# Identity products on TensorE in the waits ahead of three feed-forwards and one attention of a four-layer gated network

### Which function is being tuned?

```python
x = x + tanh(g_xattn[0]) * L0_xattn(ctx, layernorm(x), ...)     # 8 heads
x = x + tanh(g_ffn[0])   * L0_ffn(layernorm(x), ...)            # 8 experts, top 2
x = x + tanh(g_xattn[1]) * L1_xattn(layernorm(x), ctx, ...)     # depooling
x = x + tanh(g_ffn[1])   * L1_ffn(layernorm(x), ...)            # 16 routed, 2 shared experts
x = x + tanh(g_xattn[2]) * L2_xattn(layernorm(x), ctx, ...)     # 16 heads of 64
x = x + tanh(g_ffn[2])   * L2_ffn(layernorm(x), ...)            # only the chosen tokens of each sequence
x = x + tanh(g_xattn[3]) * L3_xattn(ctx, layernorm(x), b, len)  # 16 heads of 8
x = x + tanh(g_ffn[3])   * L3_ffn(layernorm(x), ...)            # 128 -> 512 -> 128
return x

def L2_ffn(x, ...):
    weights = (x @ router_w)[..., 0] + router_b[0]
    topv, topi = top_k(weights, 64 of 512 in the original, 16 of 128 here)
    x_sel = x[bidx, sel_idx]                       # 15 kept tokens a sequence
    q, kk, v = rope(rmsnorm(x_sel) @ wq), rope(... @ wk), ... @ wv
    x1 = x_sel + softmax(q kk / sqrt(hd) + m_sel) v @ wo
    x2 = x1 + gelu(rmsnorm(x1) @ w1) @ w2
    out = zeros.at[bidx, sel_idx].set(x2 * w_sel)
    return out + x * (1 - sel_mask)

def L3_xattn(memory, query, b, seq_len):
    logits = Q Kh / sqrt(8) + b + mask(seq_len)    # 16 heads, 128 x 128
    return softmax(logits) Vh
```

### What was edited?

`idle_products` puts `count` products of the 128 x 128 identity with itself, repeated four times (128 x 512, f32), into a PSUM bank. No instruction reads them, and each bank is overwritten by the kernel's own work later. They wait for no semaphore of their own and signal none. They stand in TensorE's stream at seven places: ahead of the first wait of `middle_layers`' head (3), ahead of the router's transpose in `layer2_ffn` (4), behind it (3), behind the scores (5), behind the attention's output projection (4), ahead of the first row of `layer3_attention` (6), and behind the folded weights in `layer3_ffn` (3): 28 products.

```diff
@@ middle_layers, TensorE
+                idle_products(nc, K, K.T[:, 1, :], 3)
                 pe.wait_ge(prepared, 3)
                 rows(0)
                 gate(0)
@@ layer2_ffn, TensorE
                 pe.wait_ge(K.w_loaded[5], K.w_count[5])
                 pe.wait_ge(loaded, 32)
+                idle_products(nc, K, K.J[:, 0, :], 4)
                 pe.wait_ge(event["router"], 1)
                 nc.tensor.transpose(K.S[0:NB, 0, 0:P], wr[:, :], ident[:, :]).then_inc(event["router_turned"], 1)
+                idle_products(nc, K, K.J[:, 0, :], 3)
                 pe.wait_ge(event["places"], 1)
...
                     if g % 2:
                         m.then_inc(event["scores"], 1)
+                idle_products(nc, K, K.J[:, 1, :], 5)
                 pe.wait_ge(event["blocked_v"], 8)
...
                 m.then_inc(event["attn_projected"], 1)
+                idle_products(nc, K, K.T[:, 0, :], 4)
                 pe.wait_ge(event["x1n"], 1)
...
+def idle_products(nc, K, bank, count):
+
+    for _ in range(count):
+        nc.tensor.matmul(bank, K.w["ident"][:, :], bc(K.w["ident"][:, :].unsqueeze(1), [P, 4, P]), start=True, stop=True)
+
@@ layer3_attention, TensorE
+                idle_products(nc, K, K.T[:, 0, :], 6)
                 turn_x(0)
                 score(0)
                 turn_x(1)
```

### What did one profiled run look like?

How to read it: one execution, slowest core, us unless ns; L and a number is a source line. 1 busy time by engine, 2 the same in 40 slices (tenths; PEclk the granted TensorE clock), 3 DMA queues, 4 the chain that set the end, 5 groups by cost and what they waited for, 6 DMA issues and landing times. The chain is left out here.

```text
span 1517.1 us, 28941 instructions
## 1 busy us (share of the span) xinstructions
PE 1344.9 (89%) x11139; PEld 999.9 (66%) x11139; DVE 1077.6 (71%) x2357; ACT 702.0 (46%) x1099; POOL 568.7 (37%) x588
## 2 busy tenths in 40 slices
PE   2999979999899799999999999999666499899788
PEld 2666647777566578888888788878554255555456
DVE  5677757777788478888888888876463667777632
ACT  0666633445333144444444444444344166666534
POOL 2444437443333423344444445444300333433221
PEclk9999989999999899999999999999776599999989
DMA  6332204331232201000000011100000000000001
GB/s 189 86 131 80 72 1 168 113 113 57 61 82 60 71 5 39 22 24 23 22 22 22 35 36 36 39 9 1 8 3 1 11 10 10 12 10 10 2 21 35
DMA packets 58840, 66.52 MB, mean 44 GB/s; under 512 B 8474, under 2 KB 46084, under 8 KB 58452
## 3 DMA queue, kind: packets, MB, share of 16 engines
q1 hardware_dynamic: 57440, 64.18, 14.1%
q10 hardware_dynamic: 1268, 0.53, 0.1%
HBM read 62.09 MB, written 2.49 MB: 43 GB/s over the span
## 5 line engine op out<-in xcount | busy, mean ns | idle before, releaser
L2192 POOL TENSOR_TENSOR l_exp<-l_exp,l_rec 128x1024 f32<-128x1024 f32 x64 | 121.4, 1898 | 319.6 <-DVE l_rec L2007 319.6
L1866 PE MATMUL J<-l_ctxT,w_wkv 128*128 128x128 f32 x1024 | 124.8, 281 | 8.4 <-DMA l_ctxT<-in_ctxT 8.4
L1866 PEld LDWEIGHTS J<-l_ctxT,w_wkv 128*128 128x128 f32 x1024 | 118.8, 194 | 12.3 <-issue 8.5
L1879 PE MATMUL J<-w_wkv,l_ctxT 128*128 128x512 f32 x256 | 120.6, 593 | 0.0
L2005 DVE TENSOR_REDUCE l_rec<-l_exp 128x8 f32<-128x1032 f32 x64 | 78.6, 1228 | 48.0 <-ACT l_exp L2135 48.0
L1991 DVE TENSOR_REDUCE l_top<-S 128x8 f32<-128x1024 f32 x64 | 78.0, 1219 | 31.4 <-PE S L1906 31.0
L2924 ACT COPY l_expT<-T 128x1024 f32<-128x1024 f32 x64 | 64.8, 1012 | 61.1 <-PE T L2823 61.1
L2823 PE MATMUL T<-w_ident,l_exp 128*128 128x128 f32 x512 | 70.9, 283 | 23.5 <-ACT l_exp L2919 23.5
L2130 ACT COPY l_qT<-J 128x512 f32<-128x512 f32 x64 | 37.5, 586 | 113.7 <-PE J L1894 113.7
L2823 PEld LDWEIGHTS T<-w_ident,l_exp 128*128 128x128 f32 x512 | 58.6, 145 | 47.2 <-ACT l_exp L2919 47.2
L2121 ACT ACTIVATE l_kT<-J,l_neg_nullk 128x512 f32<-128x512 f32 x64 | 43.5, 680 | 92.1 <-PE J L1866 92.1
(11 more groups left out here) (459 smaller groups left out, 3472.9 us busy)
## 6 DMA issues: line engine op xcount, KB each, us to landing
m_spread<-m_kept SPq DMA_DIRECT2D x32, 512.0 KB, 5.6
l_ctxT<-in_ctxT SPq DMA_DIRECT2D x64, 128.0 KB, 2.9
m_spread<-m_kept SPq DMA_DIRECT2D x32, 256.0 KB, 4.7
l_fold_w<-in_up_w SPq DMA_DIRECT2D x9, 512.0 KB, 4.0
l_fold_w<-in_down_w SPq DMA_DIRECT2D x9, 512.0 KB, 3.8
ctx<-in_ctx SPq DMA_DIRECT2D x8, 512.0 KB, 5.0
x<-in_x SPq DMA_DIRECT2D x4, 512.0 KB, 7.4
l_mask_bc<-in_mask_BxS_fk SPq DMA_DIRECT2D x4, 512.0 KB, 5.9
```

The source lines that it names most:

```text
L1866: m = nc.tensor.matmul(K.J[:, i, t * P:(t + 1) * P], K.w["wkv2"][:, j, f:f + P], ctxT[:, b % 4, j, :], start=(j == 0), stop=(j == 1))
L1879: m = nc.tensor.matmul(K.J[:, 0, :], ctxT[:, b % 4, j, :], K.w["wkv2"][:, j, f:f + 512], start=(j == 0), stop=(j == 1))
L2192: nc.gpsimd.tensor_tensor(exp[:, s, :, 0:P], exp[:, s, :, 0:P], bc(rec[:, s, :].unsqueeze(2), [P, NT, P]), ALU.mult)\
```

### How fast was the old version?

| what | value |
|---|---|
| measured, median of 3 (lowest to highest) | 1516.73 us (1515.98 to 1518.34) |
| the profiled execution's own time, and its span | 1518.9 us, 1517.1 us |
| mean granted clock of TensorE | 0.952 |
| busy share: PE, DVE, ACT, POOL | 89%, 71%, 46%, 37% |
| granted clock in 210 to 220, 220 to 230, 230 to 240 us (head of `middle_layers`) | 0.62, 0.50, 0.86 |
| granted clock in 1090 to 1100, 1100 to 1110, 1110 to 1120, 1120 to 1140 (head of `layer2_ffn`) | 0.50, 0.50, 0.65, 1.00 |
| granted clock in 1140 to 1150, 1150 to 1160, 1160 to 1170, 1170 to 1180 (its later part) | 0.71, 0.50, 0.59, 1.00 |
| granted clock in 1190 to 1200, 1200 to 1210, 1210 to 1220, 1220 to 1230 (head of `layer3_attention`) | 0.50, 0.50, 0.53, 1.00 |
| granted clock in 1430 to 1440, 1440 to 1450, 1450 to 1460 (head of `layer3_ffn`) | 0.89, 0.50, 0.93 |
| TensorE idle ahead of the first product of `middle_layers` (L1105, at 219.28 us; first DVE instruction of the block at 215.78) | 5.47 us |
| TensorE idle ahead of the probabilities' transposes (L2443, at 1144.28), and ahead of L2460 (at 1161.32) | 5.25 us, 4.36 us |

### What happened to the run time?

About level: a run takes 0.28% less time than it did.

The kernel with the 28 products took 1513.82 us (median of 20 runs, 1504.92 to 1520.78) beside 1518.03 us (20 runs, 1515.98 to 1519.65) for the kernel before: a ratio of 0.9972, with an interval of 0.9959 to 0.9985. That is 4 us less where 15 were forecast. The spread between the 20 runs of each program grew from 3.7 to 15.9 us (when the kernel before was timed again beside the experiments, it spread by 8.2 us over 34 runs). The profiled execution of after took 1512.0 us with a span of 1510.2 us and a mean granted clock of 0.969.

What follows compares the result with a forecast made beforehand. The prediction took chains through several engines as the bound, with TensorE's links at the 0.50 clock after idle stretches. Its terms (minus 5, minus 7.5, minus 1.5, minus 2, plus 1) summed to minus 15: 1502 us, range 1493 to 1511.

Steps and rivals of the forecast that it cites:

- The attention of layer 3: Layer 3's attention: six products end 2 us behind the first row, about three and a half slow units give back 7: net minus 5.
- The five products behind the scores: Layer 2's feed-forward: five fit in 5.25 us; if the clock stays high, line 2451 falls from 7.02 us to 3.5.
- The four products ahead of the normalised rows: Layer 2's feed-forward, behind the projection: four fit in 4.36 us; small links and first expansion fall by 4 together.
- The head of that block: Layer 2's feed-forward head: four products end some 3 us late, the spread and gathering give back 4 to 5: minus 1.5.
- The two other heads: Middle layers' head: 2 us overrun, links give back 4, minus 2; last feed-forward: transposes pushed 2.5 to 3 us, plus 1.
- The other side: All places: the clock doesn't rise during the products, overruns stand as loss, about 1530 us; slower by over 0.2%: 0.06.

### Why was the prediction wrong?

The direction was right and the size was not: 1502 us and 15 less were forecast, with 1493 to 1511 as the range, and 4 less were measured (1513.82 against 1518.03, ratio 0.9972). The step that failed is the one that the large terms shared: that a clock raised by the products, or held by them, would stay high for the work behind them. In the attention of layer 3, behind the scores of layer 2's feed-forward and in the head of the middle layers it fell to 0.50 again behind idle times of 0.8 to 1.7 us, left open between the products and that work or within it. So the main cause of the measured outcome is that only the feed-forward of layer 2 kept anything that can be measured of what its products did: with its 16 products alone the kernel measured 0.9973 (0.9961 to 0.9984) of before, the whole change's gain, and in the traces that block took 72.0 us instead of 76.5.

- **The attention of layer 3, forecast minus 5.** The prediction let the six products start so late that they would end some 2 us behind the first row, with no gap left. In the trace they started 8.7 us ahead of the row and ended ahead of it. So they delayed nothing, but TensorE then idled 1.65 us for the row and 0.77 for the keys, the clock fell from 1.00 to 0.50 during the first score, and the units ran as slowly as before; the attention took 241.0 us against 241.2, and its six products alone measured 0.9991 (0.9979 to 1.0002). The size of the term, 5 us, was right for a clock that holds: with 9 products ahead and one behind the first row's transpose, and none elsewhere, no idle time is left ahead of the first score. The clock stayed at 1.00, the first score took 1.13 us instead of 1.78, the attention took 234.3 us, and the kernel measured 0.9967 (0.9954 to 0.998), 5 us less. Six products ahead and four more between the first steps, with the 1.65 us left open, measured 1.0003 (0.9988 to 1.0019). So the open gap goes with the fall, but it isn't certain that the gap alone makes it: two of the twelve runs of that last kernel took 1512.6 and 1512.7 us, as if the clock had held, and the kernel that held it had a longer stretch of products too (9.5 us ahead of the row, not 7).
- **The five products behind the scores, forecast minus 3.5 and more.** They fitted into their wait (4.56 us), and the transposes of the probabilities behind them got faster (0.63 and 0.66 us for 1.08 and 1.11). But the 16-column product of the probabilities with the values took 6.52 us and, in the run with this block's products alone, 7.02 as before, not 3.5. Behind the five stand idle times of 0.76 and 1.23 us. Without the five the block's other products measured 0.9966 (0.9952 to 0.9981), no smaller a gain than with them. That it is the idle time here too is argued from the attention's run, and was not tried. Of the 7.5 us that the prediction gave to everything behind the scores in this block, the trace of the changed kernel shows 3.7.
- **The four products ahead of the normalised rows.** This step held in the traces: the first product of the small feed-forward, the expansion, fell from 6.18 to 3.89 us and its transposes from 1.12 to 0.66; here the transposes follow the last product at once. Alone, though, the four measured 0.9993 (0.9982 to 1.0003), with runs in two groups some 4 us apart, so that neither their 2 us nor no gain is excluded.
- **The head of that block, forecast minus 1.5 with an overrun of 3 us.** In the run with this block's products alone the overrun was 1.9 us and was hidden, since VectorE was at other work until 1105.09 us anyway. The seven products of the head alone measured 1.0007 (0.9993 to 1.0021). Their trace shows the failed step again: the chain was 1.1 us ahead when it began to gather the chosen rows, the clock fell behind idle times of 1.04 and 1.20 us, it rose again later than before, and the gathering took 8.9 us instead of 7.0. In the run with all 16 of the block the same work, behind the same seven products, took 5.9 us, so what the seven give isn't the same each time.
- **The two other heads, forecast minus 2 and plus 1.** Alone they measured 0.9995 (0.9984 to 1.0006). In the trace of the changed kernel the first rows of the middle layers came 1.2 us later, the links behind them ran fast until the clock fell behind an idle time of 1.46 us, and at 236.26 us both kernels were at the same instruction. In the last head the clock did stay at 1.00; the products pushed the rows' transposes by 1.8 us, the faster links returned that, and the last feed-forward took 78.0 us instead of 78.4.
- **The other side, a loss from overruns to about 1530 us** (the five overruns listed for it add up to 16 us, which would be 1533), did not appear: in every trace the clock rose during each longer group of products.

Most of the gain comes from the seven and the four of the feed-forward together (0.9966, against 1.0007 and 0.9993 apart). Why they are worth more together isn't shown. The traces show one part: in the three kernels with the four products and none in the attention, the attention itself took some 2.2 us less (239.0 to 239.1 us, 1193.02 to 1431.97 in the kernel with all 16), though its code was that of before, because its clock rose earlier; in the traces of before, of the two outer heads' products alone and of the seven alone it took 241.2, 241.2 and 241.1. Whether the rise comes earlier because of the four, or by chance in those three runs, stays open.

### What carries over to other kernels?

Let products that only keep TensorE's clock up reach to the first real instruction, and judge them by the durations of the instructions behind them, not by the granted clock over the stretch that they themselves fill. An overrun of 0.6 us was cheaper here than a gap of 1.65 us: 234.3 us against 241.0 for the stage. Time such a change over ten runs or more, and by place: 20 runs of the changed kernel spread over 15.9 us, four times what it gained.

### What did the runs show of the hardware?

- With idle time of 1.65 and 0.77 us behind 7 us of dense products (those of the identity, on all 128 rows of the array), the clock fell from 1.00 to 0.50 within the attention's first score; with both filled, by more products, it did not fall, and a later idle time of 1.21 us in that same run didn't bring it down either. Behind the products of the last feed-forward's head it stayed at 1.00 over idle times of 0.84 and 1.28 us, and in the head of layer 2's feed-forward it fell behind 1.04 and 1.20. So the length of a gap alone doesn't tell whether the clock falls.
- Scores that use 32 rows of the array did not bring it down: they ran at 1.00 from the first one when nothing was idle ahead of them.
- The same four products at the head of `layer2_ffn`, each time behind some 7 us without work, took 5.34 us in one kernel and 5.90 in another: the moment of the rise isn't tied to the instructions ahead of it. By the Trainium skill, page "TensorE: Matmul & The Clock Gate", section "What's actually happening", the activity monitor's window is free-running and doesn't reset when the kernel starts, so that the point of the rise varies from run to run; the traces agree with these 5.34 and 5.90 us.
- The totals spread with it: runs of the changed kernel span 15.9 us, and the attention with products between its first steps fell into two groups, 2 runs at 1512.6 and 10 at 1519.8 to 1522.6 us. The kernel with the gap filled spans 0.9 us in its five.
